# Routing weights of layer 2 applied to the experts' inner values, and two steps of layer 0 moved by one

## The edit

Layer 2: eight tiny matmuls a bank spread each expert's routing weight over the 64 rows of its hidden values (two banks, steps 36 and 38). VectorE multiplies the four hidden tiles by them in place. One group of eight matmuls of 128 rows, in one bank at step 41, then sums over all experts, and VectorE adds the bank to x once. Layer 0: the exponential of the keys' norm comes at step 12 on ScalarE, the output projection at step 14 on TensorE (13 before), and its reader and what follows on VectorE one step later.

```diff
-DOWNS = {0: ((39, 6), (50, 7)), 2: ((36, 6), (39, 7), (41, 6), (44, 7)), 3: ((43, 6), (43, 7), (46, 6), (46, 7))}
+DOWNS = {0: ((39, 6), (50, 7)), 2: ((41, 6),), 3: ((43, 6), (43, 7), (46, 6), (46, 7))}
...
     if l == 2:
-        return [(2 * k + 1, [(2 * m + s, [(m, 64 * s, 64)]) for m in range(4 * k, 4 * k + 4)])
-                for k in (0, 1) for s in (0, 1)]
+
+        return [(3, [(None, [(m, 0, 128) for m in range(8)])])]
...
-                yield 13
+                yield 14 if l == 0 else 13
                 ps = unit(7, "y", p)
...
+            def weights_over_rows(p):
+
+                for k in (0, 1):
+                    yield 36 + 2 * k
+                    ps = unit(6 + k, "row_weights", p, k)
+                    pe.wait_ge(*seen("comb", p))
+                    for e in range(8 * k, 8 * k + 8):
+                        r, m = 64 * (e % 2), e // 2
+                        mm = pe.matmul(ps[r:r + 64, (m % 4) * T:(m % 4 + 1) * T], comb[:, e:e + 1].to_broadcast([T, 64]),
+                                       ident[0:T, 0:T], start=True, stop=True, skip_group_check=True)
+                    mm.then_inc(*filled("row_weights", p, k))
...
                     elif l != 3:
+                        if l == 2:
+                            yield from weights_over_rows(p)
+                            yield at
                         last, outs = downs[i]
                         ps = unit(DOWNS[l][i][1], "down", p, i)
-                        pe.wait_ge(*seen("hidden", p, last))
+                        pe.wait_ge(*(seen("scaled", p, last) if l == 2 else seen("hidden", p, last)))
...
                                    scale=1.0 / DH).then_inc(*emptied("k_ss", t))
+                    yield 12
                     act.wait_ge(*empty("k_ss", t))
                     act.activation(ktmp[0:96, 0:CH], ktmp[0:96, 0:CH], ACT.Exp, scale=-0.5).then_inc(*did("k_rms", t))
...
-                yield 14
+                at = 15 if l == 0 else 14
+                yield at
                 dve.wait_ge(*full("y", p))
...
-                yield from norm("F", p, X, F, 15, 22)
+                yield from norm("F", p, X, F, at + 1, 22)
...
+                    if what == "down" and l == 2:
+                        for k in range(4):
+                            yield (37.8, 38, 39, 39.5)[k]
+                            if k % 2 == 0:
+                                dve.wait_ge(*full("row_weights", p, k // 2))
+                            dve.wait_ge(*seen("hidden", p, k))
+                            ins = V_.tensor_tensor(hm[:, k, :], hm[:, k, :],
+                                                   unit_ps("row_weights", p, k // 2)[:, 2 * T * (k % 2):2 * T * (k % 2 + 1)], ALU.mult)
...
+                        yield at
+                        dve.wait_ge(*full("down", p, 0))
+                        V_.tensor_tensor(X, X, unit_ps("down", p, 0)[0:T, 0:D], ALU.add).then_inc(*emptied("down", p, 0))
```

More of the change, by code:

```diff
@@ L787, in experts @@
                 for at, what, i in pieces(l, 0, 0):
-                    yield at
+                    if what == "up" or l != 2:
+                        yield at
                     if what == "up":
@@ L1505, in ffn @@
                                  w["bv", l][0:T, :].rearrange("t (h d) -> t h d", h=H)[:, :, 0:DH], ALU.add).then_inc(*did("attn", p))
-                yield 14
+                at = 15 if l == 0 else 14
+                yield at
                 dve.wait_ge(*full("y", p))
                 V_.tensor_tensor(yb[:, :], unit_ps("y", p)[0:T, 0:D], w["bo", l][0:T, :], ALU.add).then_inc(*emptied("y", p))
-                yield 14.5
+                yield at + 0.5
                 dve.wait_ge(*empty("y", p))
                 m = link(V_.tensor_tensor(X, X, yb[:, :], ALU.add), F)
-                yield 15
+                yield at + 1
                 dve.wait_ge(*m)
-                yield from norm("F", p, X, F, 15, 22)
+                yield from norm("F", p, X, F, at + 1, 22)
                 if p and layer(p - 1) != 1:
@@ L1575, in experts @@
                 for at, what, i in pieces(l, 3, 2):
+                    if what == "down" and l == 2:
[6 more added lines that the diff above has]
+                                                   unit_ps("row_weights", p, k // 2)[:, 2 * T * (k % 2):2 * T * (k % 2 + 1)], ALU.mult)
+                            if k % 2:
+                                ins.then_inc(*emptied("row_weights", p, k // 2))
+                                dve.wait_ge(*empty("row_weights", p, k // 2))
+                                dve.sem_inc(*did("scaled", p, k))
+                            else:
+                                ins.then_inc(*did("scaled", p, k))
+                        yield at
+                        dve.wait_ge(*full("down", p, 0))
+                        V_.tensor_tensor(X, X, unit_ps("down", p, 0)[0:T, 0:D], ALU.add).then_inc(*emptied("down", p, 0))
+                        dve.wait_ge(*empty("down", p, 0))
+                        dve.sem_inc(*did("x_out", p))
+                        return
                     yield at
```

## What the kernel has to compute

```python
def _L2_ffn_ref(hidden_states, gate_w, w1, w3, w2):
    x = hidden_states.reshape(-1, h)
    logits = jnp.einsum('th,eh->te', x, gate_w)
    probs = jax.nn.softmax(logits, axis=-1)
    topk_w, topk_idx = jax.lax.top_k(probs, TOP_K)
    topk_w = topk_w / jnp.sum(topk_w, axis=-1, keepdims=True)
    one_hot = (topk_idx[..., None] == jnp.arange(N_EXPERTS)).astype(topk_w.dtype)
    scores = jnp.einsum('tk,tke->te', topk_w, one_hot)
    g = jnp.einsum('th,ehi->tei', x, w1)
    u = jnp.einsum('th,ehi->tei', x, w3)
    act = jax.nn.silu(g) * u
    expert_out = jnp.einsum('tei,eih->teh', act, w2)
    out = jnp.einsum('teh,te->th', expert_out, scores)
    return out.reshape(b, s, h)
```

## The kernel as it stood

| | |
|---|---|
| time, median of 3 runs | 2461.34 us (2460.5 to 2464.89) |
| the profiled execution: time, span | 2464.05 us, 2462.2 us |
| granted TensorE clock, mean | 0.979 |
| TensorE (PE) busy | 2249.7 us, 91% |
| VectorE (DVE) busy | 1825.3 us, 74% |
| ScalarE (ACT) busy | 1191.0 us, 48% |
| chain that ended last | PE 65%, DVE 20%, issue 7%, ACT 5% |

### One profiled run, no edit

One profiled execution on the slowest core, in us unless ns is written; L12 is line 12 of the kernel. 1 busy time (PEld: TensorE's weight loads), 2 busy tenths in 40 slices (PEclk: granted clock), 3 DMA queues, 4 the chain that ended last, 5 costly groups with the idle time before them and its releaser, 6 DMA issues.

```text
span 2462.2 us, 47083 instructions
## 1 busy us (share of the span) xinstructions
PE 2249.7 (91%) x16926; PEld 1402.8 (57%) x16926; DVE 1825.3 (74%) x4358; ACT 1191.0 (48%) x2557; POOL 792.7 (32%) x796
## 2 busy tenths in 40 slices
PE   4888988899999999999999898888888899999997
PEld 2455655666655555555555454555555566666666
DVE  2677777886677777777777677878788887777774
ACT  2666666554333333333333335556566655555553
POOL 5211111104456666565756563111111111111000
PEclk6899999999999999999999999999999999999998
DMA  2452222210001011011110123232223332233210
GB/s 78 142 165 52 62 69 69 69 33 35 27 22 48 22 48 44 26 53 35 51 35 35 59 52 124 68 107 75 71 68 79 79 78 79 79 80 80 71 33 3
DMA packets 55475, 154.07 MB, mean 63 GB/s; under 512 B 12700, under 2 KB 17764, under 8 KB 52684
## 3 DMA queue, kind: packets, MB, share of 16 engines
q1 hardware_dynamic: 55244, 151.06, 21.6%
HBM read 123.76 MB, written 27.06 MB: 61 GB/s over the span
## 4 chain that ended last, share of the span: by engine, by line
PE 65%; DVE 20%; issue 7%; ACT 5%; POOL 2%; DMA 1%; DVEq 0%; SPq 0%; ACTq 0%; POOLq 0%
PE bank L972 9%; PE bank L1021 9%; DVE mxp L1708 7%; PE bank L924 7%; PE bank L1000 6%; PE bank L979 4%; PE bank L852 4%; PE bank L794 4%; PE bank L922 3%; PE bank L693 2%; PE bank L818 2%; DVE early L1704 2%; PE bank L666 2%; PE bank L977 1%; DVE x L1594 1%
## 5 line engine op out<-in xcount | busy, mean ns | idle before, releaser
L1261 ACT ACTIVATE P<-bank 128x400 f32<-128x400 f32 x1304 | 643.5, 505 | 800.9 <-PE bank L979 572.4
L1708 DVE TENSOR_REDUCE mxp<-bank 100x1 f32<-100x482 f32 x1152 | 746.1, 655 | 298.2 <-PE bank L924 152.6
L924 PE MATMUL bank<-KS,qreg 97*128 97x482 bf16 x1152 | 433.9, 377 | 73.9 <-DVE mxp L1708 58.1
L633 POOL TENSOR_TENSOR accP<-accP,P 128x400 f32<-128x400 f32 x352 | 366.9, 1042 | 330.6 <-ACT P L1249 199.0
L979 PE MATMUL bank<-qreg,KS 128*128 128x200 bf16 x2304 | 392.3, 251 | 10.6 <-ACT qreg L1278 7.4
L1704 DVE CUSTOM_DVE_ANT_0 early<-bank,early 100x482 f32<-100x482 f32 x384 | 245.8, 656 | 94.8 <-PE bank L924 88.3
L1021 PE MATMUL bank<-P,vreg 128*128 128x400 f32 x768 | 312.6, 502 | 0.8 <-ACT P L1249 0.8
L979 PEld LDWEIGHTS bank<-qreg,KS 128*128 128x128 bf16 x2304 | 218.3, 100 | 161.4 <-issue 32.0
L1249 ACT ACTIVATE P<-P 128x400 f32<-128x400 f32 x232 | 124.5, 537 | 381.1 <-DVE P L1733 368.2
L1000 PE MATMUL bank<-P,vreg 128*32 128x300 f32 (+1 forms) x4608 | 269.2, 341 | 2.9 <-ACT P L1261 0.6
L535 POOL TENSOR_TENSOR rstd_S<-rstd_S,half_power 100x1 f32<-100x1 f32 x32 | 17.6, 550 | 670.2 <-DVE rstd_S L1338 670.1
(11 more groups left out here) (237 smaller groups left out, 3453.1 us busy)
## 6 DMA issues: line engine op xcount, KB each, us to landing
KS<-scratch_k SPq DMA_DIRECT2D x288, 90.4 KB
KS<-scratch_odd SPq DMA_DIRECT2D x288, 90.4 KB
ctxT<-in_ctxT SPq DMA_DIRECT2D x31, 768.0 KB, 4.6
scratch_k<-kpreg SPq DMA_DIRECT2D x12, 1084.5 KB, 4.7
scratch_odd<-kpreg SPq DMA_DIRECT2D x12, 1084.5 KB, 4.9
switch_w<-in_swq SPq DMA_DIRECT2D x8, 1280.0 KB, 6.2
switch_w<-in_swv SPq DMA_DIRECT2D x8, 1280.0 KB, 5.7
vreg<-in_ctxN SPq DMA_DIRECT2D x8, 768.0 KB, 4.2
```

The lines of the kernel that those rows point to most:

```text
L633: pool.tensor_tensor(dst, dst, src, ALU.add).then_inc(*did("p_added", s, g, c))
L924: mm = pe.matmul(dst, qreg[0:BIAS_ROW + 1, t % 2, own], KS[0:BIAS_ROW + 1, h // 2, cols], start=True, stop=True)
L1261: act.activation(P[0:CW, n, :], bank[c % 2][0:CW, 0:GW], ACT.Exp).then_inc(*did("exp", s, g, c))
L1708: V_.reduce_max(mxp[:, GH * g + i, ch:ch + 1], src, AX).then_inc(*did("max_chunk", t, n))
```

## Measured

| | before | after |
|---|---|---|
| time, median | 2467.2 us (20 runs) | 2456.68 us (20 runs) |
| lowest to highest | 2460.5 to 2476.47 us | 2445.34 to 2464.64 us |
| profiled execution, span | 2462.2 us | 2446.4 us |

What follows compares the result with a forecast made beforehand. The prediction took TensorE and VectorE in turn to bound the kernel where layer 2's experts run. From 2461.3 us it took 10 us for layer 2 and 4 us for layer 0: 2447 us, range 2433 to 2460.

Steps and rivals of the forecast that it cites:

- Two engines in turn, paid out only where TensorE stood idle: Layer 2's down projections: VectorE saves 3.9 us a slot, TensorE idles 1.28; 1.2 us a slot counted, 10 us over eight.
- TensorE practically level: Layer 2's down projections: TensorE's new passes take 4.2 us a slot against 4.45 us for the old.
- The strongest way to the slower side: Layer 2: weight passes in 64-column tiles cost 4.2 us, not 2.3; 2473 us in all; chance of slower 0.09.
- Layer 0 gives back 4 us: Layer 0's output projection waits 8 to 9 us for ScalarE's copy of attnT; a step later, half returns: 4 us.

## Afterwards

### Why the prediction was right in sum and wrong in one step

The forecast was 2447 us from 2461.3, that is 14 us less; 12.6 us less by the ratio (0.9949) was measured. The median of 2456.68 us is inside the range of 2433 to 2460, whose anchor lay 6 us below before's later median. Of its two terms, 10 us from layer 2 and 4 us from layer 0, the first held and the second failed, so the near match of the sum is in part luck.

In what follows a period is the time of one slot, counted from the last combination of a slot's maxima to the next slot's. Periods 2 to 6 lie in layer 0; 18 to 25 hold layer 2's eight down projections. "At full clock" means a granted TensorE clock of 1.00 over the whole period; a slow stretch is one at 0.50.

**The main cause** is VectorE's lighter load at layer 2's down projections. With layer 2's part alone the kernel took 0.9952 of the time before, with layer 0's part alone 0.9998. With eleven multiply-adds put back on VectorE at their old steps, on the changed kernel, it took 1.0023 of the time before: the gain was gone, and periods at full clock took 58.4 us where the change has 56.3 and the kernel before 57.6.

**Two engines in turn, paid out only where TensorE stood idle: right in the main.** The forecast took 3.9 us off VectorE in each of eight slots, but counted only 1.2 us a slot, 10 us in all. Measured at full clock: 57.6 to 56.3 us, 1.27 us in each of periods 21 to 23, and 0.99, 1.63 and 0.34 us in the three after them. With 1.27 us taken for 18 to 20 too, where the kernel before had slow stretches, that is 10.6 us in all, an estimate. VectorE had 3.4 us less to do a slot, and 0.8 of the 1.27 us was TensorE's idle time; the other 0.4 us came off TensorE's busy time. The idle time saved sat in one hole, where VectorE was finishing its sixteen multiply-adds: TensorE was busy 1.35 us of 2.50 before and 2.48 after.

**TensorE practically level: right in direction, mis-sized.** 4.2 us of passes were forecast against 4.45 before. The trace has 14.5/256 and 15.7/128 us a pass, 32 x 0.057 + 16 x 0.123 = 3.8 us. The strongest way to the slower side was that the weight passes, with 64 columns of weights each, would cost as much as passes with 128. They took 0.057 us each, against 0.132 us for a pass with 128 columns in the same layer, so it did not come about. The Trainium skill says of this, in TensorEngine Tiling (Array Packing), Theoretical Speedup, that a dimension of at most 64 gives two tiles, up to twice as fast. The trace agrees where the sizes differ in nothing else: passes over 128 rows with 100 moving columns took 18.1/256 = 0.071 us with 64 columns of weights and 0.132 us with 128, a ratio of 1.9. The weight passes, over 100 rows, are shorter still, and no run shows why. That TensorE is held in full after the change was shown by making the weight passes twice: 1.43 us more of TensorE lengthened the slot by 1.4 us. By the same reckoning the 0.4 us taken off TensorE, which the forecast set at nothing, is about a third of the gain.

**Layer 0 gives back 4 us: wrong.** The forecast expected half of an 8 to 9 us wait of the output projection for ScalarE's copy of attnT to come back when the projection starts a step later. The wait was read rightly. With the projection alone moved, slots with keys take 64.0 us instead of 65.05 at full clock, and TensorE no longer waits for the copy of attnT; the exponential added nothing to it. At full clock the first five periods of the layer would win 1.06 + 4 x 1.08 = 5.4 us, an estimate from the one at 55.77 us, which fell to 54.71, and those at 65.05 us, which fell to 63.97. The last two got 0.2 and 0.8 us longer in every profile with the move, which leaves 4.4 us, the forecast's size. But the slots seldom kept their gain, since TensorE's clock fell in them. Of the five periods 2 to 6, slow stretches stood in 26 of 30 over six profiles with the move, and in 1 of 10 over two profiles without it. One costs at least 65.5 - 64.0 = 1.5 us, more than the 1.1 won. The timed runs bear this out: the granted clock over the whole program, averaged over the runs, was 0.975 with layer 0's moves alone (12 runs) and 0.978 for the kernel before (29 runs timed beside them). Timed alone, the three moves together brought nothing (0.9998, 0.9982 to 1.0014).

What is missing in the forecast's reasoning is this clock: it entered no term. It took layer 0's 4 us back. The forecast's sum came out because about 12 us came from layer 2, where it had 10, and none from layer 0, where it had 4.

In the profiles of the kernel before and of the changed one the clock also seems to give in layer 2. Periods 17 to 26 took 601.5 us before and 583.9 after, 17.6 us apart, of which 10.6 at full clock and 7.0 the clock's. With the old down projections, slow stretches stood in 8 of 18 periods (18 to 23 in three profiles: of the kernel before, and with layer 0's part or its projection alone). With layer 2's new form they stood in 0 of 12 (alone, and in the full change), and in 1 of 6 when its weight passes were made twice. The timed runs do not bear this out as a gain: the mean clock was 0.979 with layer 2's part alone (12 runs) against 0.978 before, and the 0.9952 measured for it is 11.8 us, hardly more than the 10.6 at full clock.

Nor does the removed hole explain most of these stretches. It lies 17.5 to 20 us into the period. Of the nine slow stretches in the three profiles with the old form, only one began behind it, 20.3 us into its period; two began at 5.7 us and six at 42.0 to 44.2 us, behind the second hole, which the changed kernel still has. Why they are rarer there stays open. Period 20 before and then after, 3 us of that hole and 3 us shortly behind it:

```profile
1743.70:1746.70 3.00, 1.84 (x11) 1.42 (x11) 2.97 (x8) 1.31 (x4) 0.00 (x0) 0.86 0.61 238
1747.00:1750.00 3.00, 2.43 (x19) 1.31 (x22) 0.92 (x2) 1.35 (x3) 0.00 (x0) 0.50 0.79 224
```

```profile
1739.20:1742.20 3.00, 1.53 (x12) 1.12 (x12) 2.56 (x6) 1.70 (x4) 0.00 (x0) 1.00 1.06 383
1742.50:1745.50 3.00, 2.91 (x46) 2.10 (x43) 1.71 (x4) 2.00 (x4) 0.00 (x0) 1.00 0.65 245
```

Why the clock falls more often in layer 0 with the move stays open. The hole that comes ahead of it is as deep in both kernels. Before and then after (3 us of hole, then 3 us shortly behind it):

```profile
242.80:245.80 3.00, 1.08 (x5) 0.47 (x6) 2.72 (x11) 1.24 (x4) 0.00 (x0) 1.00 0.45 119
246.30:249.30 3.00, 3.00 (x37) 2.30 (x36) 2.69 (x9) 1.24 (x3) 0.00 (x0) 1.00 0.95 291
```

```profile
241.50:244.50 3.00, 1.04 (x5) 0.43 (x6) 2.71 (x12) 1.28 (x4) 0.00 (x0) 1.00 0.38 103
245.00:248.00 3.00, 3.00 (x24) 1.69 (x24) 1.54 (x6) 0.73 (x2) 0.00 (x0) 0.50 0.94 281
```

TensorE works 1.08 us of 3 in one and 1.04 in the other; only behind the second does the clock stand at 0.50, and the same busy 3.00 us hold 24 entries for 37. The Trainium skill states, in TensorE: Matmul & The Clock Gate, Part 1, that the gate's counting runs free of the program, so that one kernel meets it in different phases. That would let a slot of another length meet it otherwise; the two stretches agree with it, but no run here tells it apart from other causes. The slot's own work is not what decides: with the eleven multiply-adds crowded behind the addition in layer 2, and layer 0 as in the change, periods 3 and 4 have the same busy TensorE within 0.02 us in each 2.5 us over the 12.5 us up to the hole's end, and the clock stays at 1.00 in the first and falls in the second.

### What to carry to other kernels

Where two engines bind in turn, count a saving on one only up to the other's idle time in that stretch, and then expect the other to be paid in full. Work that piles up on VectorE can cost twice if TensorE starves behind it, once as the hole and again as the slow clock after it, as it did here with the work crowded into four steps; so look at where in the slot a saving falls, not only at its size. Before counting a small wait of about a microsecond as won in a kernel whose TensorE clock falls now and then, time the small part by itself, and compare the granted clock too, over many runs: two profiles alone made the clock look like a gain in layer 2 that the timed runs do not show.

### What the runs showed of the hardware

- The granted clock of TensorE has two levels here, 1.00 and 0.50 (2.4 and 1.2 GHz), and it fell behind stretches in which TensorE was partly idle: with VectorE's work crowded into four steps, TensorE was busy 0.77 and then 1.48 us of 2.50, and the clock over the next 2.5 us was 0.52. It fell at this place in seven of the eight layer 2 slots of that run. TensorE was never idle for more than 1.2 us at a time ahead of the fall shown.
- The same hole does not always bring the fall: 1.08 us busy of 3.00 kept the clock at 1.00, 1.04 of 3.00 was followed by 0.50. Within one run the same slot work was followed by a fall in one slot and not in the one before it.
- Executions of one kernel differ by it: the changed kernel took 2445.34 us in a run with a mean clock of 0.982 and 2464.64 us in one with 0.971, 0.8% apart, which is more than the change itself brought.
- Where TensorE and VectorE do the same work at the same clock, slots repeat to 0.03 us from run to run (layer 1, periods 9 to 15, in all profiles). So slots at full clock show differences of a few tenths of a microsecond, which medians over ten runs could not tell.
